# Another fill for a software-pipelined graph attention kernel: output bias first, scores of the first duo early

**Profiler page.** The page is one execution under the profiler, slowest core; times in us unless marked ns, Lnnn a source line. Parts: engine busy times, 40 slices in busy tenths (PEclk is TensorE's granted clock), DMA queues, the critical chain, the costliest instruction groups (busy, mean ns, idle before and its releaser), DMA issues.

```text
span 937.4 us, 25570 instructions
## 1 busy us (share of the span) xinstructions
PE 898.2 (96%) x8653; PEld 524.2 (56%) x8653; DVE 766.8 (82%) x1308; ACT 755.4 (81%) x2246; POOL 552.4 (59%) x557
## 2 busy tenths in 40 slices
PE   3988999999999999999999999999999999999985
PEld 1444656555556555565655555655556565556653
DVE  5877888888888888888888888888888888878783
ACT  4678888888888888888888888888888888887782
POOL 4556656665565665565666556566556566643461
PEclk9999999999999999999999999999999999999999
DMA  8447787887677797677788767788766778867367
GB/s 243 108 102 152 144 173 182 186 197 159 158 159 174 173 204 174 147 170 168 176 185 195 161 157 162 168 179 204 170 160 155 173 175 188 191 137 140 96 154 162
DMA packets 375047, 156.18 MB, mean 167 GB/s; under 512 B 324185, under 2 KB 375010, under 8 KB 375010
## 3 DMA queue, kind: packets, MB, share of 16 engines
q1 hardware_dynamic: 374992, 155.70, 73.3%
q10 hardware_dynamic: 18, 0.00, 0.0%
HBM read 54.99 MB, written 25.17 MB: 86 GB/s over the span
## 4 chain that ended last, share of the span: by engine, by line
PE 88%; DMA 4%; DVE 3%; SPq 2%; ACT 1%; issue 1%; POOL 0%; ACTq 0%; DVEq 0%
PE ps_qk L338 38%; PE ps_m L338 37%; PE ps_s L394 7%; PE ps_s L383 3%; DMA pt<-parts 2%; PE ps_qk L383 2%; PE ps_m L383 2%; DMA ht<-h_parts 1%; DMA w_raw_k<-in_L_gnn_Wk 1%; DMA x_res<-in_x 0%; SPq L236 0%; ACT s L708 0%; SPq L212 0%; SPq L221 0%; DVE parts L912 0%
## 5 line engine op out<-in xcount | busy, mean ns | idle before, releaser
L1149 POOL TENSOR_TENSOR s<-s,inv_sums 128x768 f32<-128x768 f32 x122 | 179.3, 1469 | 232.7 <-DVE inv_sums L857 231.2
L604 ACT ACTIVATE s<-s,neg_max 128x128 f32<-128x128 f32 x732 | 282.4, 389 | 4.9 <-DVE neg_max L876 4.9
L338 PE MATMUL ps_m<-w_hi_v,ht 128*128 128x384 f16 x768 | 197.7, 326 | 0.0
L338 PE MATMUL ps_qk<-ht,w_hi_q 128*128 128x512 f16 x576 | 173.0, 382 | 8.8 <-DVE w_lo_q L758 3.4
L338 PE MATMUL ps_qk<-ht,w_hi_k 128*128 128x512 f16 x576 | 171.9, 380 | 0.0
L1141 POOL TENSOR_TENSOR x_res<-x_res,out_bias 128x768 f32<-128x768 f32 x60 | 110.3, 1838 | 59.2 <-DMA x_res<-in_x 59.1
L604 ACT ACTIVATION_READ_ACCUMULATOR s<-s,neg_max 128x1 f32 x732 | 138.2, 189 | 0.0
L338 PE MATMUL ps_m<-w_lo_v,ht 128*128 128x384 f16 x384 | 125.2, 326 | 0.0
L338 PE MATMUL ps_m<-w_hi_f,ct_hi 128*128 128x384 f16 x366 | 119.9, 328 | 3.4 <-DVE ct_lo L1006 2.0
L338 PE MATMUL ps_m<-w_lo_f,ct_hi 128*128 128x384 f16 x366 | 119.9, 328 | 0.0
L338 PE MATMUL ps_m<-w_hi_f,ct_lo 128*128 128x384 f16 x366 | 119.8, 327 | 0.0
(11 more groups left out here) (134 smaller groups left out, 1861.0 us busy)
## 6 DMA issues: line engine op xcount, KB each, us to landing
x_in<-in_x SPq DMA_DIRECT2D x128, 192.0 KB, 2.9
x_res<-in_x SPq DMA_DIRECT2D x128, 192.0 KB, 2.7
out<-y SPq DMA_DIRECT2D x120, 192.0 KB, 2.2
adj_in<-in_adj SPq DMA_DIRECT2D x32, 64.0 KB, 2.2
pt<-parts SPq DMA_TRANSPOSE x128, 3.8
out<-x_res SPq DMA_DIRECT2D x8, 192.0 KB, 2.7
ht<-h_parts SPq DMA_TRANSPOSE x64, 4.0
w_raw_q<-in_L_gnn_Wq SPq DMA_DIRECT2D x1, 576.0 KB, 5.4
```

The costliest lines, as they stand in the source:

```text
L338: last = mm(psum, parts_a[a](i), parts_b[b](i), start=n == 0, stop=n == len(todo) - 1)
L604: last = activation(s[:, buffer(ku), i, hd, :], s[:, buffer(ku), i, hd, :], ACT.Exp, bias=neg_max[:, ku, i, hd:hd + 1], accum_out=sums[:, ...
L1149: nc.gpsimd.tensor_tensor(s[:, buffer(ku), i, :, :], s[:, buffer(ku), i, :, :], inv_sums[:, ku, i, :].unsqueeze(2).to_broadcast([128, HEAD ...
```

**Timings so far.**

| | us |
|---|---|
| median of 3 runs | 942.59 (941.02 to 945.87) |
| the profiled execution | 939.24 |
| its span | 937.4 |
| PE busy | 898.2 (96%) |
| DVE busy | 766.8 (82%) |
| ACT busy | 755.4 (81%) |
| POOL busy | 552.4 (59%) |

**Task.**

```python
# x: (128 graphs, 128 nodes, 384) f32; adj: (128, 128, 128) bool; 6 heads of 64
h = relu(layernorm(x))
q, k, v = heads(h @ Wq + bq), heads(h @ Wk + bk), heads(h @ Wv + bv)
probs = softmax(q @ k.T / 8 + where(adj, 0, -9e15))
out = x + (probs @ v).reshape(...) @ Wf + bf
```

**Modification.** Everything acts in slots -5 to 3; the loop and the ending keep their code. Wf is loaded behind Wq and Wk instead of behind Wv, and the x rows of duo 3 later. The bias is reduced ahead of Wq and Wk. The output bias product goes ahead of the first tile (slot -3). In the first tile the six products with the upper part of Wq come first, and only the three with its lower part wait for that part. The spreading matmul of the second scale goes ahead of the second tile of slot -1. In slot 0 the scores of duo 0 follow the first tile, and those of duo 1 stand at the slot's end, both in `ps_s`; the softmax of duo 0 is in slots 0 and 1, and that of duo 1 in slots 1 and 2. The lower part of Wf is made by GpSimd (two operations, slot 1) instead of VectorE (one, slot 0), and the first mask in slot -1. Not shown in the diff: new semaphores; q and k maxima together with their biases' in one tile `largest_qk`, which one reduction joins; `spread_of`, one of the two halves of `spread`; `masked_scores` of duo 1 reads `ps_s`; the mask takes its duo as an argument.

```diff
...
-                def load_x(i, semaphore, value):
-                    u, r = t + LOAD, (k + LOAD) % RING
+                def load_x(i, semaphore, value, back=0):
+                    u, r = t + LOAD - back, (k + LOAD - back) % RING
                     if valid(u):
...
-                def turn(i):
-                    u, b, ku = t - 2, k % 2, (k - 2) % RING
+                def turn(i, back=2):
+                    u, b, ku = t - back, (k - back) % 2, (k - back) % RING
                     if valid(u):
...
                 if static and t < RING:
-                    if t != 1 - TURN:
+                    if t not in (-TURN, 1 - TURN):
                         for i in range(2):
                             load_x(i, h_ready, t + LOAD - RING + 1)
+                    if t == 2 - LOAD:
+                        load_weight("f", Wf)
                     for i in range(2):
...
                     for i in range(2):
-                        store(i, y_ready, 2 * (t - LATE) + 1 + i)
-                        turn(i)
+                        if t == 1:
+                            turn(i, 1)
+                        elif t != 2:
+                            turn(i)
                 elif k % 2 == 0:
...
                 if static and t == 1 - TURN:
+                    for i in range(2):
+                        load_x(i, h_ready, t + LOAD - RING, 1)
                     load_weight("v", Wv)
-                    load_weight("f", Wf)
                     for i in range(2):
...
-            def split_product(psum, parts_a, parts_b, inc):
+            def split_product(psum, parts_a, parts_b, inc, upper_first=False):
                 todo = [(a, b, i) for i in range(KT) for a, b in ((0, 0), (0, 1), (1, 0))]
+                if upper_first:
+                    todo.sort(key=lambda part: part[0])
                 for n, (a, b, i) in enumerate(todo):
+                    if upper_first and n == 2 * KT:
+                        pe.wait_ge(w_lo_ready, 1)
                     last = mm(psum, parts_a[a](i), parts_b[b](i), start=n == 0, stop=n == len(todo) - 1)
...
                     spread_power(0)
+                    output_bias()
...
                             wait(pe, h_turned[b], 8 * (t + AHEAD) + 16)
-                    if static and t == -AHEAD and i < 2:
-                        wait(pe, w_lo_ready, 1 + i)
+                    first = static and t == -AHEAD and i == 0
+                    if first:
+                        wait(pe, w_hi_ready, 1)
+                    if static and t == -AHEAD and i == 1:
+                        wait(pe, w_lo_ready, 2)
                     wait(pe, qk_out, 3 * (t + AHEAD) + i - 1)
-                    if k % 2 == 1 and i == 0:
+                    if k % 2 == 1 and i == 0 and (not static or t > 1):
                         wait(pe, masked, 2 * t + 1)
...
                                   [lambda i: w_hi[wn][:, i, at], lambda i: w_lo[wn][:, i, at]],
-                                  [lambda i: ht[:, group, :, i, :], lambda i: ht[:, group, :, KT + i, :]], (qk_ps, 1))
+                                  [lambda i: ht[:, group, :, i, :], lambda i: ht[:, group, :, KT + i, :]], (qk_ps, 1), first)
...
                         wait(pe, w_lo_ready, 3)
-                    if k % 2 == 1:
+                    if k % 2 == 1 and (not static or t > 1):
                         wait(pe, masked, 2 * t + 2)
...
                     if static and u == 0:
-                        wait(pe, w_lo_ready, 4)
+                        wait(pe, w_lo_f_ready, 1)
                     projection_product(ps_m[:, i, 0:FEAT], i, k % 2, (proj_ps, 1))
...
                     wait(pe, qk_out, 3 * t + 6)
-                    if static and t == 0:
-                        wait(pe, ob_ready, 1)
-                        wait(pe, unscale_ready, 3)
                     wait(pe, ct_lo_ready, t - 3)
+                    if static and t < FIRST:
+                        wait(pe, masked, 2 * t)
                     for i in range(2):
...
-                qk_tile(0)
+                def first_scores(d):
+                    for i in range(2):
+                        wait(pe, masked, 2 * (d - 1) + 1 + i)
+                        score_products(ps_s[:, i, :, :], 0, slice((2 * d + i) * NODES, (2 * d + i + 1) * NODES))
+
                 if static and t == -1:
                     turn_largest(1)
+                    qk_tile(0)
+                    spread_power(1)
                     qk_tile(1)
-                    spread_power(1)
                     qk_tile(2)
-                    output_bias()
                     return
+                if static and t == 0:
+                    qk_tile(0)
+                    wait(pe, qk_out, 6)
+                    wait(pe, ob_ready, 1)
+                    wait(pe, unscale_ready, 3)
+                    first_scores(0)
+                    values(0)
+                    values(1)
+                    qk_tile(1)
+                    qk_tile(2)
+                    first_scores(1)
+                    return
+                qk_tile(0)
                 values(0)
...
                     qk_upper(0)
+                    upper_weight("v")
                     qk_upper(1)
-                    upper_weight("v")
+                    norm(0)
                     qk_upper(2)
-                    norm(0)
                     norm(1)
...
                     return
+                if static and t == 0:
+                    qk_upper(0)
+                    exponentials(0, 0, 0, 0)
+                    exponentials(0, 0, 0, 1)
+                    v_upper(0)
+                    qk_upper(1)
+                    v_upper(1)
+                    exponentials(1, 0, 0, 0)
+                    qk_upper(2)
+                    exponentials(1, 0, 0, 1)
+                    norm(0)
+                    norm(1)
+                    upper_h()
+                    return
+                if static and t == 1:
+                    qk_upper(0)
+                    upper_probs(0, 0, 0)
+                    v_upper(0)
+                    v_upper(1)
+                    exponentials(0, 1, 1, 0)
+                    qk_upper(1)
+                    exponentials(0, 1, 1, 1)
+                    upper_probs(1, 0, 0)
+                    norm(0)
+                    qk_upper(2)
+                    norm(1)
+                    upper_h()
+                    return
+                if static and t == 2:
+                    qk_upper(0)
+                    v_upper(0)
+                    v_upper(1)
+                    exponentials(1, 1, 1, 0)
+                    qk_upper(1)
+                    exponentials(1, 1, 1, 1)
+                    norm(0)
+                    qk_upper(2)
+                    norm(1)
+                    upper_h()
+                    return
                 last, older = (k - 1) % RING, (k - 2) % RING
                 if k % 2 == 1:
-                    exponentials(1, t - 2, older, 0)
-                    exponentials(1, t - 2, older, 1)
+                    if not static or t != 3:
+                        exponentials(1, t - 2, older, 0)
+                        exponentials(1, t - 2, older, 1)
                     upper_context(0)
...
                 if t == -4:
+                    largest_of_bias()
                     largest_of("q")
                     largest_of("k")
-                    largest_of_bias()
-                    common_power(0, 3)
-                    scales_qk()
+                    largest_of_qk()
                 if t == -3:
                     low_weights("qk")
-                if t == 0:
-                    low_weights("f")
...
                 last, older = (k - 1) % RING, (k - 2) % RING
+                if static and t == -4:
+                    spread_of(0, 2, 2)
+                    common_power(0, 3)
+                    spread_of(1, 2, 2)
+                    scales_qk()
+                    spread_done()
+                    mean_and_variance()
+                    return
                 if static and t == -2:
+                    largest_of("v")
                     qk_lower(0)
-                    largest_of("v")
+                    largest_of("f")
                     qk_lower(1)
-                    largest_of("f")
-                    qk_lower(2)
                     spread()
...
                     mean_and_variance()
+                    qk_lower(2)
                     return
...
                     mean_and_variance()
+                    low_weights("v")
+                    output_bias()
                     qk_lower(1)
-                    low_weights("v")
                     qk_lower(2)
-                    output_bias()
+                    return
+                if static and t == 0:
+                    qk_lower(0)
+                    masked_scores(0, 0, 0)
+                    maxima(0, 0, 0)
+                    masked_scores(1, 0, 0)
+                    maxima(1, 0, 0)
+                    reciprocals(0, 0, 0)
```

(100 more changed lines are left out.)

**Estimate beforehand.** The prediction took TensorE to bound the kernel, with its work unchanged and time saved only in the fill. Its terms, 2.3 + 1.9 - 1.0 + 1.2 = 4.4 us, gave 938.3 us, range 935.3 to 941.8.

**Outcome.** New time over old: 0.9963, so close to no change.

The kernel takes 939.48 us (median of 14 runs, 934.67 to 942.26) against 942.57 us before (median of 14 runs, 939.38 to 945.87). The ratio is 0.9963 with a 95% interval of 0.9945 to 0.9981, so 1.8 to 5.2 us faster. The profiled execution took 940.70 us (span 938.9 us), more than the 939.24 us of the profiled execution before. At about 882 us TensorE was still 0.3 us ahead of before at the same piece of work, and in the ending, whose code is unchanged, it lost 1.8 us: there the granted clock read less than full for longer, and from 905 us on TensorE was busy 22.57 us against 20.19.

What follows compares the result with a forecast made beforehand.

Steps and rivals of the forecast that it cites:

- 4.4 us won by slot 4: Slots before the loop: the sum 2.3 + 1.9 - 1.0 + 1.2 us, expected to reach the end.
- The prediction said 1.9 us: Slot 0: scores no longer wait for masks, so 1.9 us of TensorE idle between 45 and 50 us go.
- the prediction said 1.2: Slot 2: softmax of duo 0 is long done, so about half the idle from 65 to 75 us goes, 1.2 us.
- The start: Ahead of slot 0: bias product off the path, faster first products, less a second-scale wait; about 2.3 us at slot 0's start.
- the output bias product moved into idle time: Ahead of the first tile, where TensorE stands idle from 13.98 to 17.36 us: 1.94 us leave the path at 32.66.
- faster first products: First 18 products: bias product spends most of the slow time; up to 2.7 us less lost, 1.5 us counted.
- a wait of the second scale: Ahead of slot 0: the second scale's spreading matmul stands ahead of a tile, may cost TensorE about 1 us.
- The loss by late h: Slot 0's 12 more ScalarE exponentials delay h of duo 5; slot 2 waits for its transpose, which may eat 1 us.
- only as a danger: Slots 0 and 1: crowded ScalarE and GpSimd, with two Wf passes, delay h beyond the fill's saving; kernel about 945.5 us.
- all that the fill saves reach the end: From slot 4 on: TensorE is nearly always busy, so what the fill saves, 4.4 us, should reach the end.

**Why the prediction came out right, and where its steps did not.**

**The main cause.** The prediction was 938.3 us with 4.4 us won by slot 4, the slot from which TensorE is nearly always busy; measured were 939.48 us, 3.1 less than before, and 4.1 us at slot 4. The gain comes from slots 0 to 3, where the scores of duo 0 now follow the first tile and its softmax starts a slot earlier. With this part alone the kernel took 0.9965 (0.9945 to 0.9985) of the time before, and with the whole change 0.9963 (0.9945 to 0.9981); with the part ahead of slot 0 alone it took 0.9998 (0.9980 to 1.0015). From the start of slot 0 to that of slot 4 TensorE took 49.34 us before, 46.15 with the whole change and 46.10 with this part alone. In the trace, the old slot 0 made TensorE wait 0.45 us for the last lower part of K and 1.69 us until the masked scores had left the banks of the next tile. The new slot 0 uses only the two score banks and has neither wait: from the start of slot 0 to that of slot 1 it takes 11.24 us (33.85 to 45.09) instead of 13.35 (34.76 to 48.11), 2.1 us less. The prediction said 1.9 us. In slot 2 the wait for K fell from 1.39 to 0.83 us and that for transposed probabilities, 0.30 us, went, while that for masked scores stayed at 0.67 us; slots 2 and 3 together took 24.38 us instead of 25.40. That is 1.0 us less; the prediction said 1.2.

The part from slot 0 on also makes the lower part of Wf on GpSimd instead of VectorE and the first mask a slot earlier; these were not run apart. VectorE's pass over Wf did not hold up the masks of slot 0, as it ended at 38.4 us before, and VectorE masked from 45.10 us on without a gap.

**The start was overrated.** The prediction gave the part ahead of slot 0 2.3 us: 1.94 for the output bias product moved into idle time and 1.5 for faster first products, less 1 for a wait of the second scale (which makes 2.4). The two savings came in: 1.94 us off the path, and 4.34 us instead of 6.61 us for the first 18 products. The second is 2.3 us against the execution before; with the output bias product alone put back at the end of slot -1 the 18 products took 5.86 us, which makes 1.5. What came instead of that 1 us of waiting was more. VectorE now reduces Wv ahead of the first lower part of Q, and Wv landed only at 21.2 us, so TensorE waited 1.42 us; in slot -1 the lower part of Wv and the output bias stand ahead of a lower part of K, and TensorE waited 1.71 us. With 0.31 us at the second scale, 0.9 us was left at slot 0. Even this is in part a draw: with nothing changed ahead of slot 0, slot 0 started at 34.10 us in one execution and at 34.76 in the one of before, as the same products reached the fast rate 1.4 us sooner. With VectorE's order of slots -2 and -1 as before (the old order) in the whole change both waits went, and slot 0 started at 32.53 instead of 33.85 us. With that order and slots 0 to 3 as before, slot 4 started 2.05 us sooner than before, and about 3.5 by the estimate that takes out a fall of the granted clock on the way; the kernel took 0.9982 (0.9962 to 1.0002) of the time. So the start has a worth of its own only with that order, and it does not add up with that of slots 0 to 3: with both, slot 4 started 4.5 us sooner than before (79.56 us). The prediction read only TensorE's side of the new order; the order of the engine that feeds it decided.

**The loss by late h did not come.** The prediction took off 1.0 us, because 12 more exponentials on ScalarE in slot 0 would delay h of duo 5 and its transpose. GpSimd finished that h at 50.8 us, and the last values product ended at 50.1 us, so the transpose was issued at 51.00 us, right behind the two transfers that wait for the values, and slot 2's first tile waited 1.67 us for it, as before (1.69). It was a tie and no loss. That the sum, 4.4 us, came near the 4.1 us at slot 4 was luck: the start was put 1.4 us too high, and this loss of 1.0 us, which did not come, made up for it.

**Behind a sooner start stood the mask of duo 2.** With the new slots 0 to 3 a sooner start brought slot 4 little: with the old order of VectorE slot 0 gained 1.3 us and slot 4 0.4. The two operations of GpSimd on Wf, 2.11 and 2.37 us, delayed the mask of duo 2 to 65.3 us. With one operation of 1.41 us on VectorE in their place, and the old order too, the mask came at 61.0 us, and slot 4 started at 78.46 instead of 79.56 us. The kernel took 0.9941 (0.9912 to 0.9969) of the time before, with the old order alone 0.9966 (0.9952 to 0.9979); these overlap, so in the times this step is not shown. The prediction named this work only as a danger; in the change as made it lay just off the path, since the mask was ready at 66.20 us and VectorE was free for it at 66.3.
The Trainium skill, GPSIMD Engine Reference, section 4.1 (Engine selection), sends elementwise work of two inputs to VectorE, as GpSimd takes about twice as long. The trace shows 2.11 and 2.37 us against 1.41 us, so 1.5 and 1.7 times, and a subtraction of the same shape (128x768) took 1.65 us on GpSimd and 0.96 us on VectorE; for this kernel the measured factor of 1.5 to 1.7 holds. The larger cost is that GpSimd needs two operations where VectorE scales and subtracts in one.

**Not all of the lead reached the end.** The prediction let all that the fill saves reach the end, since TensorE is nearly always busy from slot 4 on. This step failed in the trace. In the profiled executions that have the new slots 0 to 2, TensorE waited 1.4 to 3.4 us between 105 and 200 us for transposed probabilities, in the one of before not at all, and in those with the new start and the old slots 1.1 us. In the profiled execution after, 3.2 us of the 4.1 went there (from 200 to 880 us it waited 0.9 us more for such transposes, the one before 1.1), and at about 882 us it was 0.3 us ahead of the one before. In the ending it then lost 1.8 us: both executions waited 1.99 us at about 917 us, after which the granted clock read 0.50, 0.73, 0.84 and 0.59 in the four stretches of 3 us from 918 to 930 us in the one after, and 0.62 and then three times full in the one before. The median difference of 3.1 us fits a lead of 4.1 us less some of this, but its interval, 1.8 to 5.2 us, allows the whole lead too. Why those transposes land late, one 5.75 us after its issue against a median of 3.9, was not tried and stays open.

**What to carry to other kernels.**

When products move in a software pipeline, write down for every engine what stands ahead of the one instruction that frees the next bank; a reduction that waits for a load must not stand there. Scores that use only their own banks can go ahead of products that need the others. Judge a change of the fill by where the first full slot starts (4.1 us sooner here), as single times of one kernel scatter by 6 to 8 us; but look first whether the products ran at the same rate in both traces, which alone made 0.7 us at slot 0 and 1.5 us behind it here.

**What the runs showed of the hardware.**

Before the change, the first products take 0.43 us each and, from about 22.4 us on, 0.215 us; with the bias product from 13.54 us on, the fast rate is there for nearly all of them, and with TensorE idle from 14.4 to 17.58 us it comes at 21.3 us. With the same work and idle time as before the change it came at 21.0 us in another execution. The granted clock column reads 1.00 in all of this, so here it does not show the level, and the duration of a product does.
The granted clock did show a fall: where TensorE had idled for 3.25 us (21.73 to 24.97 us, with only the part ahead of slot 0 changed), it read 0.50, 1.2 GHz, and products took 0.43 us for over 5 us. In the same execution it fell to 0.50 again at 52 us after a wait of 1.69 us, while in the kernel before a wait of the same length at 48.11 us was followed by full rate. It also fell to 0.50 after waits of 1.39 and 0.67 us (for the 3 us from 69 us on, with the new start, VectorE's old order and slots 0 to 3 as before) and after one of 2.31 us (at 154 us, with the bias product put back). So a wait costs more than its length in some executions, and not in others.
The Trainium skill, TensorE: Matmul & The Clock Gate, section "What's actually happening", says that "the default state is throttled, and activity releases the throttle"; the slow first products and the fall after the long wait agree with it.
